# VectorE turns the attention results of four units in 32x32 blocks, weight centring moves to ScalarE and GpSimd, and the first parts become one tile wide

**Profile.** How to read it: one execution, slowest core, us unless ns; L and a number is a source line. 1 busy time by engine, 2 the same in 40 slices (tenths; PEclk the granted TensorE clock), 3 DMA queues, 4 the chain that set the end, 5 groups by cost and what they waited for, 6 DMA issues and landing times.

```text
span 103.3 us, 2221 instructions; the slowest of 8 cores (103.0 to 103.3 us)
## 1 busy us (share of the span) xinstructions
PE 94.5 (91%) x595; PEld 55.7 (54%) x595; DVE 77.9 (75%) x328; ACT 77.1 (75%) x186; POOL 63.2 (61%) x133
## 2 busy tenths in 40 slices
PE   4989698997999999999999899999999999999910
PEld 1338477973745735663457433644453646688800
DVE  3367999999799999999998668987982220458571
ACT  3952435262958859999899899999998999688810
POOL 7765989992678379435883217510741849268870
PEclk9999999999999999999999999999999999999995
DMA  2978466343154800200000000000000110000232
GB/s 52 296 188 253 113 190 217 100 128 79 25 202 125 294 6 3 102 6 6 0 0 0 4 9 0 3 0 6 0 10 6 57 51 0 0 0 13 69 127 102
DMA packets 8219, 7.34 MB, mean 71 GB/s; under 512 B 784, under 2 KB 7952, under 8 KB 8208
## 3 DMA queue, kind: packets, MB, share of 16 engines
q1 hardware_dynamic: 7920, 6.95, 22.2%
q10 hardware_dynamic: 288, 0.26, 0.8%
HBM read 2.10 MB, written 1.05 MB: 30 GB/s over the span
## 4 chain that ended last, share of the span: by engine, by line
PE 61%; DMA 10%; ACT 8%; SPq 6%; issue 5%; POOL 3%; DVE 2%; POOLq 1%; ACTq 0%
PE ps_bank L632 16%; PE ps_bank L616 11%; PE ps_bank L598 9%; DMA dish_sb<-dish 6%; PE ps_bank L659 6%; PE ps_bank L677 4%; ACT PT L772 4%; ACT ln_squares L791 4%; PE ps_bank L641 4%; SPq L359 3%; DMA QS<-q_split 2%; DMA KS<-k_split 2%; PE ps_bank L649 2%; POOL ln_rstd L1033 2%; PE ps_bank L551 2%
## 5 line engine op out<-in xcount | busy, mean ns | idle before, releaser
L902 DVE CUSTOM_DVE_ANT_0 masked_scores<-ps_bank,causal 128x128 bf16<-128x128 f32 (+3 forms) x128 | 54.0, 486 | 4.3 <-PE ps_bank L598 4.2
L772 ACT ACTIVATE PT<-ps_bank 128x512 f32<-128x512 f32 x80 | 42.2, 606 | 2.2 <-PE ps_bank L616 1.7
L1102 POOL TENSOR_SCALAR_AFFINE_SELECT PT<-PT 128x512 f32<-128x512 f32 x32 | 19.6, 634 | 12.7 <-ACT PT L772 12.6
L598 PE MATMUL ps_bank<-KS,QS 64*128 64x128 f32 (+3 forms) x128 | 22.3, 353 | 1.0 <-DMA KS<-k_split 0.7
L616 PE MATMUL ps_bank<-QS,KS 64*128 64x512 f32 x80 | 20.8, 434 | 0.0
L632 PE MATMUL ps_bank<-PT,V 128*32 128x512 f32 x160 | 20.3, 601 | 0.1
L598 PEld LDWEIGHTS ps_bank<-KS,QS 64*128 64x128 f32 x128 | 13.3, 185 | 8.9 <-DVE m_raw L902 3.3
L616 PEld LDWEIGHTS ps_bank<-QS,KS 64*128 64x128 f32 x80 | 10.5, 184 | 6.0 <-DVE m_raw L902 1.9
L1033 POOL TENSOR_TENSOR ln_rstd<-ln_veps,powexp 128x1 f32<-128x1 f32 (+1 forms) x20 | 11.8, 590 | 1.7 <-POOL ln_veps L1039 0.2
L902 DVE DVE_READ_ACCUMULATOR2_ANT m_raw<- 128x1 f32 x128 | 10.6, 82 | 0.0
L911 DVE RECIPROCAL rz<-ps_bank 128x16 f32<-128x16 f32 x8 | 2.0, 255 | 9.5 <-PE ps_bank L641 9.5
(11 more groups left out here) (84 smaller groups left out, 129.1 us busy)
## 6 DMA issues: line engine op xcount, KB each, us to landing
QS<-q_split SPq DMA_DIRECT2D x9, 256.0 KB, 2.6
block_out<-xhat SPq DMA_DIRECT2D x8, 128.0 KB, 1.9
x_sb<-x SPq DMA_DIRECT2D x7, 128.0 KB, 5.0
KS<-k_split SPq DMA_DIRECT2D x12, 64.0 KB, 2.1
QS<-q_split SPq DMA_DIRECT2D x6, 128.0 KB, 2.2
wout_sb<-wout SPq DMA_DIRECT2D x1, 512.0 KB, 5.9
wqkv_sb<-wqkv SPq DMA_DIRECT2D x1, 256.0 KB, 3.3
x_sb<-x ACTq DMA_DIRECT2D x1, 128.0 KB, 2.9
```

Source lines behind the costliest of these rows:

```text
L598: last = nc.tensor.matmul(bank("max", n)[:, w * i:w * (i + 1)], QS[row:row + TILE, b, s, P * qt:P * (qt + 1)], KS[row:row + TILE, b, s % T ...
L772: nc.scalar.activation(PT[:, s % RING, :], bank("s", s)[:], ACT.Exp).then_inc(exp_done, 1)
L902: nc.vector.tensor_tensor_reduce(out=masked_scores[:, done % 3, 0:w], in0=bank("max", n)[:, w * i:w * (i + 1)], in1=causal[:, S - w:S], sc ...
L1102: nc.gpsimd.affine_select(out=v, in_=v, compare_op=ALU.is_ge, fill=0.0, base=0, pattern=[[0, HG], [1, P]], channel_multiplier=-1).then_inc ...
```

**Starting point.**

| what | value |
|---|---|
| median of 3 runs | 105.13 us (104.85, 105.13, 115.45) |
| span of the profiled execution, slowest core | 103.3 us (all cores 103.0 to 103.3) |
| TensorE matmul busy | 94.5 us, 91% |
| VectorE busy | 77.9 us, 75% |
| ScalarE busy | 77.1 us, 75% |
| GpSimd busy | 63.2 us, 61% |
| mean granted TensorE clock, core 0 | 0.989 |

**Reference program.**

```python
# x: (16, 512, 256); H = 16 heads of 16, 4 KV heads; weight: (256, 256); disha: (64, 256)
def _L0_attn_ref(x, Wq, Wk, Wv, Wo):
    q, k, v = x @ Wq.T, x @ Wk.T, x @ Wv.T          # split in heads, k and v repeated 4 times
    scores = jnp.einsum('bhqd,bhkd->bhqk', q, k) * SCALE + causal
    out = jnp.einsum('bhqk,bhkd->bhqd', _softmax(scores, axis=-1), v)
    return out.transpose(0, 2, 1, 3).reshape(b, s, D) @ Wo.T
def _L0_ffn_ref(x, weight, disha):
    pooled = x.reshape(*x.shape[:-1], x.shape[-1] // r, r).sum(axis=-2)
    return jnp.einsum('bsd,od->bso', x, weight) + pooled @ disha
x = x + _layernorm(_L0_attn_ref(_layernorm(x, axis=-1), Wq, Wk, Wv, Wo), axis=-1)
x = x + _layernorm(_L0_ffn_ref(_layernorm(x, axis=-1), weight, disha), axis=-1)
```

**Change tried.** For units 4 to 7 the TensorE transposes `turn_o` and `turn_o_normed` and the ScalarE copies around them are gone. VectorE reads the PSUM result, turns it in 32x32 blocks, writes the inverse sums into the same PSUM bank, scales, and turns back; the rows of Wo are permuted on the host to fit. Centring the rows of the two weights moves from VectorE to ScalarE (sums, then a biased copy), with GpSimd negating the means and adding the two feed-forward weights. Tiles 0 and 1 become parts of their own; maxima of units with several heads a bank are issued alternately for the two row halves; the weight load goes ahead of four loads of x; all order tables and the bank string are new.

```diff
+PART_TILES = [(0, (0,)), (0, (1,)), (0, (2, 3)), (1, (0, 1)), (1, (2, 3))]
+FILLERS = 11
+WOUT_BEHIND = 4
+EPS_BY_DVE = [0, 1, 2, 3, 4]
+SQUARES = {"ln2_var": "ln2_squares", "ln4_var": "ln4_squares"}
 
...
-    "turn_o": dict(enumerate([600, 1500, 2901, 4600, 7300, 7301, 7902, 7904], 0)),
-    "turn_o_normed": dict(enumerate([700, 1900, 3101, 5001, 7901, 7901, 7904, 7905], 0)),
...
+    "turn_o": {0: 603, 1: 1401, 2: 2902, 3: 4702},
+    "turn_o_normed": {0: 1005, 1: 1901, 2: 3102, 3: 5402},
...
+    "out_project": {0: 1102, 1: 2201, 2: 3402, 3: 7903, 4: 7904, 5: 7905, 6: 7908, 7: 7911},
+    "turn_x2": {0: 1402, 1: 2903, 2: 4701, 3: 7907, 4: 7909, 5: 7912, 6: 7914, 7: 7916},
+    "ffn": {0: 1902, 1: 3101, 2: 7302, 3: 7910, 4: 7913, 5: 7915, 6: 7917, 7: 7918},
...
-    "copy_o": dict(enumerate([301, 1101, 2601, 4300, 6100, 7000, 7900, 7902], 0)),
-    "copy_oT": dict(enumerate([700, 1900, 3101, 5000, 7901, 7901, 7904], 0)),
...
+    "copy_o": {0: 304, 1: 1104, 2: 2601, 3: 4301},
+    "copy_oT": {0: 901, 1: 1801, 2: 3102, 3: 5201},
+    "wo_sums": {0: -985},
+    "wo_rows": {0: -979},
+    "wf_sums": {0: -987},
+    "wf_rows": {0: -971},
...
-    "sum_wf": dict(enumerate([-996], 0)),
-    "wo_rows": dict(enumerate([-994], 0)),
-    "wf_rows": dict(enumerate([-995], 0)),
...
+    "turn_blocks": {4: 8701, 5: 8705, 6: 8708, 7: 8715},
+    "invert_blocks": {4: 8702, 5: 8706, 6: 8710, 7: 8716},
+    "norm_blocks": {4: 8703, 5: 8707, 6: 8711, 7: 8717},
+    "turn_back": {4: 8704, 5: 8709, 6: 8712, 7: 8718},
+    "ln2_var": {7: 8721},
...
+    "sum_wf": {0: -990},
+    "wo_means": {0: -983},
+    "wf_means": {0: -982},
...
+            for i in range(2, WOUT_BEHIND):
+                load_x(sp, i)
             sp.dma_start(wout_sb[:], wout).then_inc(wout_loaded, 16)
             sp.dma_start(dish_sb[:], dish2).then_inc(wout_loaded, 16)
+            for i in range(WOUT_BEHIND, UNITS):
+                load_x(sp, i)
...
+                items = MAX_STEPS[n]
+                u, _, _, heads = MAX_ITEMS[items[0]]
...
+                for k in range(heads):
+                    for item in items:
+                        _, r, s, _ = MAX_ITEMS[item]
+                        last = nc.tensor.matmul(bank("max", item)[:, w * k:w * (k + 1)],
+                                                QS[TILE * r:TILE * (r + 1), b, s + k, tokens],
+                                                KS[TILE * r:TILE * (r + 1), b, (s + k) % TG, 0:w], start=True, stop=True,
+                                                skip_group_check=True)
+                        if k == heads - 1:
+                            last.then_inc(max_in_psum, 1)
...
+            def sum_rows(which, weights):
+                for c in range(NC):
+                    last = nc.scalar.activation(w_scratch[:, NC * which + c, :], weights[:, c, :], ACT.Identity, bias=zero[:],
+                                                accum_out=w_sums[:, NC * which + c:NC * which + c + 1])
+                last.then_inc(w_summed[which], 1)
+
+            def centre_rows(which, weights, centred, done):
+                act.wait_ge(w_negated[which], 1)
+                for c in range(NC):
+                    last = nc.scalar.activation(centred[:, c, :], weights[:, c, :], ACT.Identity,
+                                                bias=w_neg[:, NC * which + c:NC * which + c + 1])
+                last.then_inc(done, 1)
+
...
+            def turn_blocks(u):
+                n = nth(DVE_AT, "turn_blocks", u)
+                dve.wait_ge(pv_done, FIRST[u + 1] // KVH)
+                if n > 2:
+                    dve.wait_ge(blocks_normed, n - 2)
+                nc.vector.transpose(o_turned[:, n % 2].rearrange("p (b h) r -> p h b r", h=HG),
+                                    bank("pv", u)[:].rearrange("p (h b q) -> p h b q", h=HG, b=NB)
+                                    ).then_inc(blocks_turned, 1)
+
+            def invert_blocks(u):
+                n = nth(DVE_AT, "invert_blocks", u)
+                dve.wait_ge(blocks_turned, n)
+                nc.vector.reciprocal(bank("pv", u)[:, 0:H], o_turned[:, n % 2, :, DH]).then_inc(blocks_z_inverted, 1)
+
+            def norm_blocks(u):
+                n = nth(DVE_AT, "norm_blocks", u)
+                dve.wait_ge(blocks_z_inverted, n)
+                if n > 2:
+                    dve.wait_ge(blocks_turned_back, n - 2)
+                nc.vector.tensor_tensor(o_blocks[:, n % 2], o_turned[:, n % 2, :, 0:DH],
+                                        bank("pv", u)[:, 0:H].unsqueeze(2).broadcast_to([P, H, DH]),
+                                        ALU.mult).then_inc(blocks_normed, 1)
+
+            def turn_back(u):
+                n = nth(DVE_AT, "turn_back", u)
+                dve.wait_ge(blocks_normed, n)
+                if u >= KEEP:
+                    dve.wait_ge(y_in_psum, u - KEEP + 1)
+                nc.vector.transpose(oT[:, u % KEEP].rearrange("p c (b q) -> p b c q", b=NB),
+                                    o_blocks[:, n % 2].rearrange("p (b c k) d -> p b c (k d)", b=NB, c=NC)
+                                    ).then_inc(blocks_turned_back, 1)
 
             def ln2_apply(u):
...
+            def sum_wf():
+                pool.wait_ge(wout_loaded, 32)
+                nc.gpsimd.tensor_tensor(wfsum[:], wout_sb[:, :, D:2 * D], dish_sb[:].unsqueeze(1).broadcast_to([P, NC, D]),
+                                        ALU.add).then_inc(wfsum_pooled, 1)
+
+            def negate_row_means(which):
+                pool.wait_ge(w_summed[which], 1)
+                nc.gpsimd.tensor_scalar(w_neg[:, NC * which:NC * (which + 1)], w_sums[:, NC * which:NC * (which + 1)],
+                                        -1.0 / D, None, ALU.mult).then_inc(w_negated[which], 1)
...
+    wo = wo.T.reshape(4, 2, 2, 16, D).transpose(1, 0, 2, 3, 4).reshape(D, D)
```

More of the change, by code:

```diff
@@ L133, in sandwich_kernel @@
     NEG = -3.0e38
+    QB = 32
+    NB = P // QB
     TILE = 64
@@ L141, in sandwich_kernel @@
     MAX_ROW, MAX_STEP = len(Q_PART), TILE // 2
-    TH = H // 2
     TG = KVH // 2
     RING = 24
-    ZERO_STEPS = 4
-    ZERO_HEADS = TH // ZERO_STEPS
     KEEP = 4
-    LOAD_AT = [(b, t) for b in range(B) for t in range(NT)]
-    PART_AT = [(b, half) for b in range(B) for half in range(HALVES)]
     UNIT_AT = UNIT_ORDER
-    ROWS_OF = [LOAD_AT.index(unit) for unit in UNIT_AT]
-    PART_OF = [rows // 2 for rows in ROWS_OF]
+    ROWS_OF = [NT * b + qt for b, qt in UNIT_AT]
+    PARTS = len(PART_TILES)
+    PART_W = [P * len(tiles) for _, tiles in PART_TILES]
+    PART_OF_TILE = {NT * b + t: j for j, (b, tiles) in enumerate(PART_TILES) for t in tiles}
+    PART_OF = [PART_OF_TILE[rows] for rows in ROWS_OF]
     GROUPS = [0, 2, 1, 3]
@@ L159, in sandwich_kernel, with has, nth, at_any @@
     FIRST = [TILES.index((u, GROUPS[0], UNIT_AT[u][1])) for u in range(UNITS)] + [len(TILES)]
+    MASKED = [s for s, (u, g, kt) in enumerate(TILES) if kt == UNIT_AT[u][1]]
     HEADS_OF = [4, 2, 1, 1]
[L162 to L167, removed]
-    NEW_PARTS = [[j for j in NEED[u] if not any(j in NEED[v] for v in range(u))] for u in range(UNITS)]
[L169 to L174, removed]
+    MAX_ITEMS = [(u, r, s, HEADS_OF[UNIT_AT[u][1]]) for u in range(UNITS) for s in range(0, TH, HEADS_OF[UNIT_AT[u][1]])
+                 for r in range(2)]
+    MAX_STEPS = []
+    for n in range(0, len(MAX_ITEMS), 2):
+        MAX_STEPS += [(n, n + 1)] if MAX_ITEMS[n][3] > 1 else [(n,), (n + 1,)]
+    MAX_DONE = [sum(k for _, _, _, k in MAX_ITEMS[:n + 1]) for n in range(len(MAX_ITEMS))]
+    NEED = [sorted({PART_OF_TILE[NT * b + t] for t in range(qt + 1)}) for b, qt in UNIT_AT]
+    NEW_PARTS = [[j for j in NEED[u] if not any(j in NEED[v] for v in range(u))] for u in range(UNITS)]
+    PE_STEPS = ["max_tile", "turn_m", "turn_o", "turn_o_normed", "pv", "transpose_x", "project_kv", "project_q", "turn_v", "wf_means",
+                "out_project", "turn_x2", "ffn"]
     def at(table, step, place):
         return [i for i, p in table.get(step, {}).items() if p == place]
+    def has(table, step, i):
+        return i in table.get(step, {})
+    def nth(table, step, i):
+        return sorted(table[step]).index(i) + 1
+    def at_any(table, step):
+        return len(table.get(step, {})) > 0
     def places(table, main):
@@ L293, in sandwich_kernel @@
         const_ready = sem("const_ready")
+        first_done = sem("first_done")
+        powexp_ready = sem("powexp_ready")
+        split_zeroed = sem("split_zeroed")
+        w_summed = [sem("wo_summed"), sem("wf_summed")]
+        w_negated = [sem("wo_negated"), sem("wf_negated")]
         k_ones_ready = [sem(f"k_ones_ready{b}") for b in range(B)]
         v_ones_ready = sem("v_ones_ready")
-        q_zeroed = [sem(f"q_zeroed{b}") for b in range(B)]
-        split_zeroed = sem("split_zeroed")
+        q_zeroed = [sem(f"q_zeroed{j}") for j in range(PARTS)]
         wfsum_ready = sem("wfsum_ready")
+        wfsum_pooled = sem("wfsum_pooled")
```

(164 more changed lines are left out.)

665 lines of the change are left out of this document (352 added, 313 removed), and 19 rows, old and new, of tables (ACT_AT, PE_AT).

**Forecast.** Bounds: the first maxima's wait for q, then VectorE nearly full beside TensorE, later TensorE alone. Gains 2.3 + 2.6 + 0.7 - 0.3 = 5.3 us gave 99.8 us, range 97.0 to 102.6 us.

**Effect.** The kernel after the change takes 108.96 us (median of 5 runs, 108.83 to 109.03) against 105.13 us before. The ratio is 1.037, with a 95% interval of 1.034 to 1.039: it is slower by 3.8 us. Ratios and intervals leave out executions in which one die ran slower than the other at a lower clock, or which took over 1.5% longer than the fastest, as the 115.45 us before.

The account below looks back on a forecast made before the run.

Parts of the forecast that it names:

- late part: The kernel's later portion, claimed 3.0 us shorter: 2.6 from TensorE's turns, 0.7 from alternating row halves, less 0.3 given back.
- The first maxima 2 to 3 us earlier, by 2.3 us: At the start: weights' work off VectorE and a half-width first part bring first maxima and VectorE's full stretch forward, 2.3 us.
- TensorE loses 4 x 0.66 = 2.6 us in the late stretch: Late, four units each lose a TensorE turn of 0.44 us and a turn back of 0.22 us, gaining 2.6 us.
- the full stretch: The later stretch where TensorE alone is full, 19.38 of 19.40 us; all of the 2.6 us was to come there.
- 0.7 us from alternating row halves: In units 6 and 7, alternating row halves may overlap the narrow maximum tiles, a gain of 0.7 us.
- Block turns cost VectorE 1.1 us a unit more and 0.3 us at the end: VectorE gains two block turns a unit, some 1.1 us, with room except among the final layer norms: 0.3 us given back.
- The way to the other side that the prediction named: Block turns of some 2 us each queue behind VectorE's last maximum, units 4 to 7 late: about 107 us; slower chance 0.05.

**Why the prediction was wrong.**

**The main cause.** The prediction forecast 99.8 us, from a start 2.3 us earlier and a late part 3.0 us shorter. The late part gave 2.4 us, and the start went the other way: the first exponential starts at 29.8 to 31.6 us, where it was 25.4 to 25.7 us. Two things in the start make up 3.9 us, as much as the whole measured loss of 3.8 us, and a run for each shows it:

1. GpSimd's fills, and the sum of the feed-forward weights that moved there, run in the same moments as VectorE's applications of mean and scale, and these stand still: 0.98, 1.90 and 1.71 us (the last for two) where one took 0.41. With three waits that let VectorE go first, and nothing else changed, the kernel took 106.97 us instead of 108.96: 2.0 us. The Trainium skill, page "SBUF — State Buffer", section "Who interferes with whom", states that VectorE in a two-port mode, which this kind of operation can enter, contends with GpSimd for a shared pair of ports and that "Whoever issues first gets the shared pair for the whole instruction". The trace agrees: a fill that began at 5.33 us, 0.12 us ahead, held the application until 0.15 us behind its own end.

2. The second unit waits for the last of its stacking transfers. SyncE's queue issues two parts of one tile with twelve transfers instead of nine, the high half of the second part's k comes last, and TensorE stands for 2.06 us. With this transfer moved forward on top of the three waits, the kernel took 105.05 us, level with before (ratio 0.999, 0.996 to 1.002): another 1.9 us. Part of these 1.9 us is the clock. After the change, the slowest core was granted 0.50 and 0.66 from 24 to 28 us, behind the gap; that is the level of 1.2 GHz for part of the time. A core that kept 2.4 GHz there in the same run finished 1.9 us earlier (104.9 against 106.8 us), and the metric is the slowest core. The Trainium skill, page "TensorE: Matmul & The Clock Gate", section "HAM oscillation — how this bites in real kernels", describes such a fall behind waits for transfers. The trace agrees in part: a wait of 2.06 us came ahead of the fall, but all eight cores waited there, for 1.76 to 2.31 us, and only five fell, the one with the longest wait not among them. With the transfer moved forward and no wait at that place, two of eight cores still fell. What decides which core falls stays open.

**What is left of the miss.** With both repaired the kernel is still 5.3 us above the forecast of 99.8. Of this the late part has 0.6 us (2.4 for 3.0), and the rest lies in the start: the first exponential is at 26.2 to 27.1 us on the cores that kept their clock and at 27.7 and 28.2 us on two that did not, not ahead of the 25.4 to 25.7 us of before. So the gain forecast for the start does not exist in this order of steps even without the two losses. VectorE also fills a part of QS now (0.91 us from 4.62 us on core 2, on the chain of waits ahead of its first application), which it did not before; no run took that out.

**"The first maxima 2 to 3 us earlier, by 2.3 us."** This step failed. It took the weights' work off VectorE's list as if q, and with it the first maxima, would move up by that time, and never asked what the work would do on GpSimd beside VectorE. The first maxima, TensorE's first scores for the row maxima, ran 2.2 us later (17.47 us against 15.28) and the second unit's 6.2 us later (23.51 against 17.32). It had also misread what the first maxima wait for. In the trace before, TensorE went into them straight from its projections of tiles 2 and 3 (13.34 + 1.89 = 15.23 us) on four cores, core 0 among them, and waited for q for 0.24 to 0.52 us on the others, so an earlier q alone was worth 0.5 us there at the most; the chain of waits through the weights and q ends at the second unit, at 17.32 us. With the fills waiting, core 0 again went straight from these projections (13.12 + 1.94 = 15.06 us) into the first maxima at 15.05 us, 0.2 us earlier than before and not 2.3. Nor did q move up: VectorE made its low half from 12.26 us, where it was 12.22, with statistics of x at 11.03 us ahead of it that were all done by 10.2 us before. No run moved these places, so how much of the gain another order would bring stays open.

The narrow part alone was tried in the changed order: with the fills waiting, a first part of two tiles started its maxima at 18.02 us and one of one tile at 15.05, and the kernel took 107.62 to 108.56 us in its three shorter runs against 106.69 to 107.14. The old order reached 15.28 us with a part of two tiles, so this is no gain over the kernel before. The step left out the three more transfers and that the second unit depends on the second part too. The trace before held the hint on GpSimd: it stood idle for 0.83 us ahead of its first fill of q, until VectorE had applied mean and scale; a wait in the code made it so.

**"TensorE loses 4 x 0.66 = 2.6 us in the late stretch."** In size the sum of the late part, 2.6 + 0.7 - 0.3 = 3.0 us, came near: from the first exponential to the end the time fell by 2.4 us (77.6 to 75.2). But not all in the full stretch, as the step had it: 0.8 us lie between the first and the last exponential and 1.6 us behind the last. That it is the block turns' own was not isolated. The block turns put alone into the old order and old banks made the kernel slower, 109.69 us, since unit 4's bank stayed taken until VectorE reached it behind its last maximum, and a score tile waited 2.73 us for it. So the saving needs the new banks and places; how much each brings stays open.

**"0.7 us from alternating row halves."** Nothing shows it: the maxima keep TensorE busy for 22.6 us against 22.3 before, and groups of eight narrow ones take 0.67 and 0.58 us of the chain where they took 0.68 and 0.50.

**"Block turns cost VectorE 1.1 us a unit more and 0.3 us at the end."** The turn took 0.71 us and the turn back 0.44 us, so the 1.1 us held. The 0.3 us at the end was not isolated; the last unit's four steps on VectorE stand in the chain of waits with 1.9 us (0.72 + 0.27 + 0.43 + 0.46). The way to the other side that the prediction named, block turns of 2 us each that finish late in a row, did not happen; the slower time came from the other end of the kernel.

**What to carry to other kernels.**

Work that leaves a full engine for an idle one is free only if the two do not hold each other up: look in the timeline at which instructions of VectorE get longer when GpSimd starts next to them, and let the one on the path go first with a wait. Before a step is priced by the work ahead of it, look at what its engine does right up to its start: a step that follows another without a wait does not move when something else gets done earlier. Ask of every part that is cut smaller how many more transfers it puts into one issuing queue, and which unit waits for the last of them. On a kernel whose time is the slowest core's, price a gap of TensorE at its length and the clock that some cores lose behind it.

**What the runs showed that was not expected.**

- An addition of two columns on VectorE, 0.17 us by itself, took 0.95 us when it fell beside GpSimd's fill. So even a tiny operation of VectorE can stand for as long as GpSimd's fill lasts.
- After the change, the transfer that the second unit waited for landed 4.1 us after its issue on core 2 and 4.3 us on core 4, where others of its kind took 1.9 us. Why it takes twice as long was not found.
- The same program loses the clock on some cores and not on others: after the change five cores had a mean granted clock of 0.980 to 0.984 and took 106.2 to 106.8 us, and three had 0.993 to 0.997 and took 104.9 to 105.4 us. The first exponential alone differs by 1.8 us.
- The old kernel hardly missed its own guard: without it the first applications stretched, and the time rose by 0.3% only, since VectorE waited for tiles of x behind them in any case.
